# A Flamingo block in which K of the next KV head is projected beside V of this one

**Trace summary.** How to read it: one execution, slowest core, us unless ns; L and a number is a source line. 1 busy time by engine, 2 the same in 40 slices (tenths; PEclk the granted TensorE clock), 3 DMA queues, 4 the chain that set the end, 5 groups by cost and what they waited for, 6 DMA issues and landing times.

```text
span 1653.6 us, 29259 instructions
## 1 busy us (share of the span) xinstructions
PE 1569.7 (95%) x7884; PEld 1302.2 (79%) x7884; DVE 1188.7 (72%) x2355; ACT 895.3 (54%) x3415; POOL 671.5 (41%) x613
## 2 busy tenths in 40 slices
PE   6999999999999999999999999999999997799998
PEld 5778787878787888787878788888888876688886
DVE  5766667677677777777777777787877885597765
ACT  4555556564646464656465555565555554455443
POOL 4443535353635354535444444454544544300000
PEclk9999999999999999999999999999999998999999
DMA  4664646464746464646555555566565645411111
GB/s 161 194 197 143 193 134 204 129 202 128 225 131 208 132 196 132 198 154 195 167 181 158 172 158 164 163 188 187 164 190 155 193 147 157 144 46 43 43 46 29
DMA packets 260149, 254.27 MB, mean 154 GB/s; under 512 B 30944, under 2 KB 178656, under 8 KB 260064
## 3 DMA queue, kind: packets, MB, share of 16 engines
q1 hardware_dynamic: 240624, 219.12, 44.9%
q10 hardware_dynamic: 19440, 34.15, 5.6%
HBM read 177.08 MB, written 76.09 MB: 153 GB/s over the span
## 4 chain that ended last, share of the span: by engine, by line
issue 43%; POOL 25%; PE 18%; DVE 7%; DMA 3%; ACT 2%; SPq 1%; POOLq 1%; DVEq 0%; ACTq 0%
POOL w_lo L606 17%; POOL ssq L601 4%; POOL ssk L601 3%; PE ps_kv L1431 2%; PE ps_kv L1432 2%; PE ps_kv L1433 2%; PE ps_q L1431 1%; PE ps_q L1433 1%; PE ps_q L1432 1%; PE ps_o L1431 1%; PE ps_o L1433 1%; PE ps_o L1432 1%; DVE work L917 1%; PE ps_s L1431 1%; PE ps_s L1433 1%
## 5 line engine op out<-in xcount | busy, mean ns | idle before, releaser
L606 POOL TENSOR_TENSOR w_lo<-raw,w_hi 128x512 fp32r<-128x512 f32 x316 | 399.2, 1287 | 1.0 <-ACT w_hi L679 1.0
L601 POOL TENSOR_TENSOR ssq<-ssq,half 128x4 f32<-128x4 f32 x128 | 156.8, 1225 | 592.8 <-DVE ssq L908 592.8
L721 ACT ACTIVATE ps_tp<-ps_s,nmax 128x128 f32<-128x128 f32 x512 | 174.0, 340 | 181.3 <-DVE nmax L952 181.3
L1431 PE MATMUL ps_kv<-w_hi,kvt_hi 128*128 128x512 f32 x640 | 258.9, 405 | 3.1 <-DVE work L934 3.1
L1433 PE MATMUL ps_kv<-w_hi,kvt_lo 128*128 128x512 f32 x640 | 251.1, 392 | 0.0
L1432 PE MATMUL ps_kv<-w_lo,kvt_hi 128*128 128x512 f32 x640 | 250.6, 392 | 0.0
L1431 PE MATMUL ps_y<-w_hi,parts 128*128 128x512 f32 x512 | 207.2, 405 | 6.1 <-DVE y L969 4.4
L1433 PE MATMUL ps_y<-w_hi,parts 128*128 128x512 f32 x512 | 203.2, 397 | 0.0
L1432 PE MATMUL ps_y<-w_lo,parts 128*128 128x512 f32 x512 | 203.2, 397 | 0.0
L679 ACT ACTIVATE w_hi<-raw 128x512 fp32r<-128x512 f32 x316 | 183.3, 645 | 9.5 <-DMA raw<-in_L_xattn_Wk 4.0
L712 ACT ACTIVATE work<-ps_kv 128x128 f32<-128x128 f32 x256 | 67.4, 278 | 189.4 <-PE ps_kv L1433 189.4
(11 more groups left out here) (339 smaller groups left out, 3440.5 us busy)
## 6 DMA issues: line engine op xcount, KB each, us to landing
raw<-in_L_xattn_Wq SPq DMA_DIRECT2D x128, 256.0 KB, 3.1
q_scratch<-work ACTq DMA_DIRECT2D x128, 256.0 KB, 2.4
work<-q_scratch SPq DMA_DIRECT2D x512, 64.0 KB, 2.2
raw<-in_L_xattn_Wo SPq DMA_DIRECT2D x128, 256.0 KB, 2.9
p_scratch<-work SPq DMA_DIRECT2D x128, 256.0 KB, 2.1
work<-p_scratch SPq DMA_DIRECT2D x512, 64.0 KB, 2.1
raw<-in_L_xattn_Wk SPq DMA_DIRECT2D x30, 256.0 KB, 4.0
raw<-in_L_xattn_Wv SPq DMA_DIRECT2D x30, 256.0 KB, 3.3
```

The source lines that it names most:

```text
L601: pow_ = lambda out, a, n: nc.gpsimd.tensor_tensor(out, a, half[:, 0:n], ALU.pow)
L606: nc.gpsimd.tensor_tensor(piece_home(w_lo, it, j), raw_piece(it, j), as_fp32(piece_home(w_hi, it, j)), ALU.subtract).then_inc(w_lo_set, 1)
L721: last = nc.scalar.activation(prob[:, r, :], ps_s[:, r * HD:(r + 1) * HD], ACT.Exp, bias=nmax[:, r:r + 1], accum_out=rsum[:, r:r + 1])
L1431: mm(out, a_hi_, b_hi_, start=k == 0, stop=False)
```

**Starting point.**

- time, median of 3 runs: 1654.95 us (1653.0 to 1655.8)
- the profiled execution: its own time: 1655.41 us
- the profiled execution: its span: 1653.6 us
- TensorE matmul (PE) busy: 1569.7 us, 95% of the span, 7884 instructions
- TensorE weight load (PEld) busy: 1302.2 us, 79%
- VectorE (DVE) busy: 1188.7 us, 72%
- ScalarE (ACT) busy: 895.3 us, 54%
- GpSimd (POOL) busy: 671.5 us, 41%
- mean granted TensorE clock: 0.991 of full speed
- DMA: 254.27 MB, mean 154 GB/s

**Computes.**

```python
x = x + tanh(g_xattn[0]) * xattn(layernorm(x), ctx, Wq, Wk, Wv, Wo, qnw, knw)
x = x + tanh(g_ffn[0]) * ffn(layernorm(x), gate_w, gate_b, w1, b1, w2, b2)

def xattn(latents, context, ...):
    kv = concatenate([context, latents], axis=1)
    q = rms_norm(heads(latents @ Wq), qnw)      # 32 heads of 128
    k = rms_norm(heads(kv @ Wk), knw)           # 8 heads of 128
    v = heads(kv @ Wv)
    probs = softmax(q @ k.T / sqrt(128))        # four q heads share a k and v
    return merge(probs @ v) @ Wo
```

**Patch.**

- In units 4 to 7 of an iteration K of the next iteration is projected, one cell in each unit; units 0 to 3 project V alone. Each cell's 24 matmuls of 512 columns become 24 of 256 for V and 24 of 256 for K. The first iteration also projects its own K. K alternates between two PSUM banks, and is transposed one unit after its projection and taken over by VectorE one unit later still.
- Every unit has two or three weight pieces (20 over eight units), where units 0 to 3 had two and units 4 to 7 three. ScalarE and GpSimd treat a unit's first piece at its start, and SyncE's queue loads the next unit's first piece ahead of its writes.
- The transposed blocks of Q are written to DRAM by SyncE's queue behind the read of the probabilities; before, ScalarE's queue wrote them at the end of its unit.
- Q always goes to one PSUM bank (but in the last iteration); before, units 5 and 7 used another.
- The router's dot products move from units 1 to 3 to units 1, 4 and 5 (one cell in an iteration) or 1 to 6 (two cells).

```diff
-        q_bank = [ps_kv1 if s in (5, 7) else ps_q[:, :] for s in range(UNITS)]
-        kv_all = ps_kv[:, :].rearrange("p (b k h d) -> p k b h d", b=NB, k=2, h=2)
+        by_pair = lambda b: b.rearrange("p (b h d) -> p b h d", b=NB, h=2)
+        v_bank = ps_kv0
+
+        def q_bank(it, s):
+            return ps_kv1 if isinstance(it, int) and it == NIT - 1 and s in (5, 7) else ps_q[:, :]
+
+        def k_bank(first, c):
+
+            return ps_kv1 if first or c % 2 else ps_kv0
...
                 return range(s * 3, s * 3 + 3)
-            return range(s * 2, s * 2 + 2) if s < CELLS else range(8 + (s - CELLS) * 3, 8 + (s - CELLS) * 3 + 3)
+            return range((s * 5 + 1) // 2, (s * 5 + 6) // 2)
...
+        def k_ahead(it, s):
+
+            return s - CELLS if s >= CELLS and not is_last(it) else None
...
+        def k_turn(it, s):
+
+            if isinstance(it, int) and it == 0 and 1 <= s <= CELLS:
+                return s - 1, s - 1, k_bank(True, s - 1)
+            if s > CELLS and not is_last(it):
+                return it * CELLS + (s - 1), s - 5, k_bank(False, s - 5)
+            if s == 0 and not (isinstance(it, int) and it == 0):
+                return it * CELLS + 3, 3, k_bank(False, 3)
+            return None
...
+        def k_taken(it, s):
+
+            if isinstance(it, int) and it == 0 and 1 <= s <= CELLS:
+                return k_turn(it, s)
+            if s > CELLS + 1 and not is_last(it):
+                return it * CELLS + (s - 2), s - 6, k_bank(False, s - 6)
+            if s < 2 and not (isinstance(it, int) and it == 0):
+                return it * CELLS + 2 + s, 2 + s, k_bank(False, 2 + s)
+            return None
...
+        def k_new(it, s):
+
+            if isinstance(it, int) and it == 0 and s < CELLS:
+                return s, s, k_bank(True, s)
+            if k_ahead(it, s) is not None:
+                return it * CELLS + s, s - CELLS, k_bank(False, s - CELLS)
+            return None
...
+            if j < 6:
+                if isinstance(it, int) and it == 0:
+                    return slot(O1 + 2 + j - 4).rearrange("p (c n) -> p c n", c=2)
+                return kv_home(t, j - 4)
+            if j < 10:
+                return slot(O0 + j - 6)
+            if j < 14:
+                return slot(Q0 + j - 10)
...
                 return kv_home(t, j - 12)
             return slot(O1 + j - 16)
...
         def split_kv(it, j):
-            return not (isinstance(it, int) and it == NIT - 1) and 12 <= j < 16
+            return not is_last(it) and j in (4, 5, 14, 15)
...
-                with eng.Fori(q * ITS, (q + 1) * ITS) as it:
+            for q in range(QUARTERS - 1):
+                with eng.Fori(max(q * ITS, 1), (q + 1) * ITS - ahead) as it:
                     body(it, q)
+                if ahead:
+                    body((q + 1) * ITS - 1, q)
...
-            return 1 if q < QUARTERS - 1 else 3
...
+            return 6 if q < QUARTERS - 1 else 5
...
                     sp.dma_start(pT[j * 32:(j + 1) * 32, :].rearrange("k (i x) -> k i x", i=4), src[j]).then_inc(p_in, 16)
 
+            def put_q(turned, half):
+
+                sp.wait_ge(q_turn, turned)
...
                 coming = [(it, j) for j in pieces_of(it, s + 1)] if s < UNITS - 1 else [(it + 1, j) for j in pieces_of(it + 1, 0)]
...
+                for where, j in coming[:1]:
+                    load_piece(where, j)
                 if since(it, s, 2):
                     turned = it * UNITS + s - 1 if isinstance(it, int) else sp.snap(it * UNITS + (s - 1))
                     put_p(turned, s % 2)
-                for where, j in coming[:1]:
-                    load_piece(where, j)
-                if since(it, s, 2):
                     get_p(turned, s % 2)
+                if not is_last(it):
+                    put_q(it * UNITS + s + 1 if isinstance(it, int) else sp.snap(it * UNITS + (s + 1)), s % 2)
                 for where, j in coming[1:]:
                     load_piece(where, j)
...
-                    for j in pieces_of(it, s):
+                    held = pieces[1:] if k and not start else []
+                    for j in pieces[:1] if k and not start else pieces:
                         low_piece(it, j)
                     if s == prep_stage(it, q):
                         ln_power(it + CELLS)
-                    if s < CELLS:
-                        pool.wait_ge(k_eps, it * CELLS + s + 1)
+                    if k:
+                        pool.wait_ge(k_eps, k[0] + 1)
                         pow_(ssk[:, 2, :], ssk[:, 1, :], 2 * NB).then_inc(k_pow, 1)
+                    for j in held:
+                        low_piece(it, j)
...
+                    pieces, k = list(pieces_of(it, s)), k_new(it, s)
+                    if not start:
+                        high_piece(it, pieces.pop(0))
                     if since(it, s, 2):
                         softmax(i - 2)
-                    q_part(i, s)
+                    q_part(i, q_bank(it, s))
...
+                    for j in pieces:
                         high_piece(it, j)
...
+                    if k:
+                        k_part(k[0], k[2])
                     if s < CELLS:
-                        kv_part(it, s)
+                        v_part(it, s)
...
                     if since(it, s, 3):
                         o_high(i - 3)
-                    put_q(i, s % 2)
+                    if is_last(it):
+                        put_q(i, s % 2)
...
-            one_cell = {1: ((0, 0), (0, None)), 2: ((0, 1),), 3: ((0, 2),)}
-            two_cells = {1: ((0, 0), (0, 1), (0, None)), 2: ((0, 2), (1, 0), (1, None)), 3: ((1, 1), (1, 2))}
+            one_cell = {1: ((0, 0),), 4: ((0, 1),), 5: ((0, 2),), 6: ((0, None),)}
+            two_cells = {1: ((0, 0),), 2: ((0, 1),), 3: ((0, 2), (0, None)), 4: ((1, 0),), 5: ((1, 1), (1, None)), 6: ((1, 2),)}
...
+                    new, taken = k_new(it, s), k_taken(it, s)
                     if since(it, s, 2):
                         row_max(i - 2)
+                    if taken and not (start and s <= CELLS):
+                        k_turned(*taken)
...
-                    if 1 <= s <= CELLS:
-                        k_turned(it, s - 1)
+                    if taken and start and s <= CELLS:
+                        k_turned(*taken)
                     sum_q(i)
...
-                    scale_q(i, s)
-                    turn_q(i, s)
+                    scale_q(i, q_bank(it, s))
+                    turn_q(i, q_bank(it, s))
...
+                    if new and not start:
+                        k_sum(new[0])
                     gate_parts(it, q, s)
...
+                    if new and start:
+                        k_sum(new[0])
                     if s < CELLS:
-                        k_sum_v_low(it, s)
-                    if s < CELLS:
-                        scale_k(it, s)
+                        v_low(it, s)
+                    if new:
+                        scale_k(new[0], new[2])
...
-            def turn_k(it, c):
-                pe.wait_ge(vlo_set, it * CELLS + c + 1)
-                pe.wait_ge(k_set, it * CELLS + c + 1)
+            def turn_k(n, c, bank):
+                pe.wait_ge(k_set, n + 1)
                 for k in range(2 * NB):
-                    last = nc.tensor.transpose(ps_kv0[:, k * P:(k + 1) * P], khat[:, k // 2, k % 2, :], ident)
+                    last = nc.tensor.transpose(bank[:, k * P:(k + 1) * P], khat[:, k // 2, k % 2, :], ident)
                 last.then_inc(tk_done, 1)
 
-            def project_kv(b, par, c_):
+            def project_pair(bank, par, c_, weights):
+
                 hi, lo = kvt_cell(kvt_hi, par, c_), kvt_cell(kvt_lo, par, c_)
-                rows = lambda t, c: t[:, c, b * 2 * S:(b + 1) * 2 * S]
-                return split_product(ps_kv1 if b else ps_kv0, [
-                    (rows(hi, c), rows(lo, c), w_slot(w_hi, KV + c), w_slot(w_lo, KV + c)) for c in range(CH)])
+                rows = lambda t, c, b: t[:, c, b * 2 * S:(b + 1) * 2 * S]
+                for b in range(NB):
...
-                    if s == 5:
-                        pe.wait_ge(vlo_set, it * CELLS + CELLS)
-                        pe.wait_ge(k_set, it * CELLS + CELLS)
-                    elif 1 <= s <= CELLS:
+                    if is_last(it) and s == 5:
+                        pe.wait_ge(kT_set, it * CELLS + CELLS)
+                    elif is_last(it) and s > 5:
+                        pe.wait_ge(q_turn, i - 1)
+                    elif not start or s:
                         pe.wait_ge(q_turn, i)
-                    elif since(it, s, 2):
-                        pe.wait_ge(q_turn, i - 1)
-                    project_q(i, s, par, first_chunk if start and s == 0 else None)
+                    project_q(i, s, par, q_bank(it, s), first_chunk if start and s == 0 else None)
...
+                    if new:
+                        number, c_, bank_ = new
+                        if start and s < CELLS:
```

(140 more changed lines are left out.)

48 lines of the change are left out of this document (24 added, 24 removed).

**Predicted.** The prediction took TensorE, busy over 95% of the time, to bound the loop: 1655 - 25 (Q waits) - 10 (dots waits) + 19 (narrow matmuls) = 1639 us, with a range of 1625 to 1662.

**Outcome.** Faster: a run takes 0.61% less time than it did.

The changed kernel takes 1644.82 us (1643.88 to 1646.22, 4 runs) where the kernel before took 1655.38 us beside it. The ratio is 0.9939, with a 95% interval of 0.9921 to 0.9956: 10.6 us less. In the profiled executions the spans are 1642.2 and 1653.6 us, and the mean granted TensorE clock is 0.984 after and 0.991 before.

A forecast was written before the change was run, and what follows sets the result against it.

The forecast's parts named there:

- The wait for Q's read nearly goes: Scores of a short unit waiting for Q's read back from DRAM, 190 to 1390 us: nearly all of 24.8 us goes.
- 9.7 us of waiting for the dots go: Transposes of latents and context waiting for the router's dots, 190 to 1390 us: 9.7 us go, as the dots move.
- VectorE ends its chain just inside the even unit: Units 4 to 7, with K's scaling and takeover added: VectorE still just fits; a few us of new waits may come.
- 24.8 and 9.7 us are what the waits cost: TensorE's recorded waits for Q's read and the router's dots, subtracted from the kernel's time as 25 and 10 us.
- The narrow matmuls cost 19 us: K and V's 1,920 matmuls of 512 columns become pairs of 256: about 19 us more TensorE work.
- the forecast's own 0.010 us a pair: TensorE: two matmuls of 256 columns cost 0.010 us more than one of 512 columns.
- Some 2 us more go or come at the ends: Ends of the kernel: some 2 us more gained or lost, beside the 1639 us sum.
- The feared 0.128 us: Narrow matmuls start every 0.128 us, not 0.118: about 50 us added, kernel 1670 us; slower by over 0.2% had chance 0.17.

**Why the prediction was right, with misses that offset each other.**

The forecast was 1639 us, faster by 16; measured were 1644.82, faster by 10.6. The direction and the main mechanism were right. That the total came so close is partly luck: the loop gained more than forecast, and the ends cost more.

**The main cause.** Evening out the units made the kernel faster. Before, units 4 to 7 had 7.2 us of work for TensorE, and two other chains needed nearly as much: a round of SyncE's queue took 7.18 us, and VectorE had about 0.42 us to spare. A delay there could become a stall of TensorE. Moving K into those units makes all units 10.0 to 10.5 us, and both chains fit. In the ten iterations from the third to the twelfth, which hold the same work in both kernels, the time fell from 857.1 to 833.0 us: 24.1 us. Parts of the change without that move all lose: the queue edits alone made the kernel 68 us slower, the moved dots alone 15 us, the narrow matmuls alone 8 us. K's move without the other edits, and the even spread of the weight pieces alone, were not tried.

**"The wait for Q's read nearly goes."** Right: 24.8 us became 5.1. It was not the earlier write by SyncE's queue that did it: with that write put back on ScalarE the wait stayed away (4.1 us), and the kernel took 1636.99 us, 8 less. The forecast had counted the write as a help.

**"9.7 us of waiting for the dots go."** Right in sign for the whole change, since even units have room for them, but not as a term by itself: moved alone, the dots made the kernel 15 us slower.

**"VectorE ends its chain just inside the even unit."** Right: in an even unit it has scaled K and then waits 1.25 us for the scores.

**"24.8 and 9.7 us are what the waits cost."** Too little. From the third to the twelfth iteration 18.0 and 9.7 us of them are recorded, 2.8 us an iteration. Adding the shortest units that the kernel before has (12.60, 13.07, 13.53, 13.53, 7.61 and three of 7.19) gives 81.9 us, and its iterations from the third to the eleventh take 85.75 on average: 3.8 us of stalls. An undisturbed iteration of the changed kernel takes 82.81. A unit with a dot shows it in small: 0.6 us of waiting is recorded, and the unit takes 14.35 us in place of 13.53. The recorded idle time begins at a matmul's modelled end, and a matmul of 512 columns is shown with 0.39 us where the next one starts after 0.227, so that each stall hides a part of itself. The Trainium skill, page "Perfetto Trace Analysis", section "Tensor Engine Instruction (MATMUL, LD_WEIGHTS)", says that the end of a TensorE instruction is computed and not observed; the overlapping durations here agree with that. By these figures 36 recorded waits hide about 6 us (an estimate, 36 x 0.16) of the 10 us that are missing over these ten iterations; the rest was not traced.

**"The narrow matmuls cost 19 us."** Near, a little high, with a wrong count behind it. The forecast counted 1,920 wide matmuls of K and V; these are three groups of 640 that write the bank of K and V, and 384 of them are Q of units 5 and 7, which the kernel before put there:

```profile
L1431 PE MATMUL ps_kv<-w_hi,kvt_hi 128*128 128x512 f32 x640 | 258.9, 405 | 3.1 <-DVE work L934 3.1
```

```profile
L1525 PE MATMUL ps_kv<-w_hi,kvt_hi 128*128 128x256 f32 x1024 | 297.2, 290 | 11.9 <-DVE work L1020 9.8 <-DVE v_lo L1028 2.1
```

The changed kernel has 3 x 1024 narrow ones, for 1,536 wide ones. At the forecast's own 0.010 us a pair they cost 15 us; at 0.1195 us a start, as in one group of the changed kernel, it would be 0.012 a pair and 19 us. Whole units say some 14 us: an undisturbed iteration is 82.81 - 81.9 = 0.9 us over the sum above, times 16. In the kernel before the same narrow matmuls cost 8 us (interval 5 to 10), partly because VectorE held units 2 and 3 in half of the iterations anyway. The feared 0.128 us did not come.

**"Some 2 us more go or come at the ends."** This is the step that failed. The start gave back 14.8 us. Of these, 5.7 are the two cells of K that are projected ahead; the last four iterations have two cells less, but they gained only 1.6 us, as TensorE's recorded waits in them rose from 15.7 to some 20 us. Most of the rest is K's single bank in the first iteration, which cost twice: TensorE waited 9.2 us in place of 3.1, and behind two of these waits it ran some 3.3 us at a granted clock of 0.50, where 256 columns start every 0.213 us in place of 0.1195, about 1.4 us lost each time (an estimate from these rows). With V projected ahead of K in units 1 to 3 of that iteration the waits were 2.8 us, the clock stayed up, and the third iteration began 8.1 us earlier. The bank rule for the first iteration stood in the diff, and was not read for its cost.

**SyncE's queue as the hidden price.** With V ahead of K alone the kernel took 1642.46 us, and the loop gave back 7 of the 8.1 us; with ScalarE writing Q as well it took 1624.93. So the write in SyncE's queue costs 8 us in one pair of kernels and about 17 in the other. The last four iterations of the changed kernel show most of the 8: they take 331.9 us, and 325.7 with ScalarE writing Q. A stretch of the changed kernel's queue shows how it comes about, with ScalarE and VectorE behind it:

```profile
1085.79 0.43 SPq L502 DMA_DIRECT2D p_scratch<-work  x1
1091.15 1.74 SPq L510 DMA_DIRECT2D work<-p_scratch  x4
1092.93 0.43 SPq L515 DMA_DIRECT2D q_scratch<-work  x1
```

```profile
1095.42 0.28 ACT L766 ACTIVATE work<-ps_q 128x128 f32<-128x128 f32 x1 [3.25 <-DMA q_scratch<-work]
```

```profile
1096.59 0.17 DVE L994 TENSOR_SCALAR ssq<-ssq 128x4 f32<-128x4 f32 x1 [2.64 <-ACT work L766]
...
1102.92 0.68 DVE L1039 TENSOR_REDUCE nmax<-ps_s 128x4 f32<-128x512 f32 x1
```

The queue issues nothing between the write of the probabilities and their read 5.4 us later, and Q's write stands behind both. ScalarE squares the next Q into the buffer that this write reads, so it waits 3.25 us until the write has landed; VectorE waits for ScalarE, also has the router's dots in this unit, and takes the row maximum late (no arrow). The unit takes 12.98 us, and 10.94 with ScalarE writing Q. In the last four iterations ScalarE's waits of this kind are 25.4 us in the changed kernel and 6.1 with Q written by ScalarE. That this is the whole of the 8 or 17 us was not shown. The Trainium skill, page "DMA: Bandwidth & Descriptors", section "Anatomy of one DMA — SWDGE (gpsimd) path", gives a DMA a fixed cost of about 2 us, mostly until the written data is confirmed; it describes another issuing path, but the trace is of the same size: the median from issue to landing was 2.9 us for the probabilities' write and 2.2 for Q's, with the moving of 256 KB in it.

**What to carry to other kernels.**

When one engine is busy 95% of the time but its stages are uneven, look at the short stages: what bounds them may be a queue or another engine whose round is as long as the stage, and moving the busy engine's own work from long stages into short ones gives slack to everything else at once, even if it makes that work a little dearer. Price such a move by whole stages, the mean against the shortest seen, and not by the recorded waits alone. Put into an in-order queue only what does not have to stand behind a wait for something else, least of all a write whose landing frees another engine's buffer, and cost the first pass through a software pipeline by itself: its waits can cost twice, once as idle time and once in the clock behind it.

**What the hardware showed that was not expected.**

- One queue that issues two writes to DRAM, and waits for each of them to land before it reads it back, pays for both in turn. With Q's write moved into SyncE's queue in the kernel before (and the weight pieces spread evenly) its round grew from 7.18 to 10.14 us, with one more DMA of 0.36 us of issue and the same bytes. ScalarE, which reuses the buffer that this write reads, waited 129.6 us for it in place of 8.2.
- The clock took part in the start's loss. From 0 to 60 us the mean granted clock of TensorE was 0.97 of full speed before and 0.91 in the changed kernel, whose TensorE stood still up to 3.85 us at a time for the K bank. Behind such a wait of 2.52 us, from 64.8 to 67.5 us, matmuls of 256 columns started every 0.213 us at the lower of the two levels (granted clock 0.50, 1.2 GHz), where 0.1195 was usual.
